# Opening of a mixture attention: first scores in the accumulator banks, one-hot transposes ahead of the values, selections beside their values

## The chip, the cores and the metric

One core of one Trainium2 chip runs the whole program. The metric is the device time of one execution in microseconds (us); less is better. TensorE (PE) does the matrix products, VectorE (DVE), ScalarE (ACT) and GpSimd (POOL) the elementwise work, SyncE (SP) issues nearly all DMA transfers.

## The reference

A small vision tower on 16 images of 38 tokens (608 tokens, width 256): patch embedding, a retention-like attention with 16 heads, a mixture attention, a third attention across the images, and an expert-choice MLP. Each stage adds to the hidden state after a layer norm. The change lies in the mixture attention (8 heads of 64, 8 experts), whose reference is, cut to its core:

```
gates = sigmoid(x @ w_gate)                        # token, head, expert
gm = one_hot(argmax(gates)) * gates                # one expert per token and head
values = einsum('bhne,ehdk,bnd->bhnk', gm, value_experts, x)
attn = softmax(causal(q * SCALE @ k.T))
out = einsum('bhij,bhjk->bhik', attn, values)
out = einsum('bhne,ehkd,bhnk->bhnd', gm, output_experts, out).sum(heads)
```

## The kernel before, in words

Everything is laid out with features on partitions and the 608 tokens in the free dimension, in two halves of 304 (HT). Heads are taken in pairs (128 features). The kernel computes a value for every expert and keeps the chosen one: for head pair c and expert e, `value(8c+e)` makes two PSUM tiles, one for each half, of six matmuls each (two blocks of the contraction, and three passes, since each fp32 operand is split into a high and a low part: lines 693 to 695 in the helper `three`). DVE copies the value of expert 0 into `vt` and then, for each further expert, overwrites the tokens that chose it (`copy_predicated`, L1864) under a mask `chosen[j]`. The masks come from the one-hot matrix of the gates. DVE makes it with tokens on partitions (L1812 to L1824), PE transposes it (`onehot_t`, L966), and from the transposed one a mask is made in either of two ways. For j = 0 to 3, `choose(j)` spreads it over 128 partitions with a bf16 matmul for each half (L919), and ACT copies it from PSUM (L1427). For j = 4 and up (FROM_PE = 4), SP writes the transposed rows to HBM once (L585) and reads each row back, broadcast to 64 partitions, two loads for each mask (`load_mask`, L571).

PSUM has eight banks. Four are the accumulators `acc` (also called `four`), which hold the output projection of a whole stage; the other four are the ring: each tile of `psum_order` takes the next bank, and PE may open it when the reader of the tile four places earlier has evacuated that. Readers count their evacuations on `act_evac` and `dve_evac`, PE its filled tiles on `tiles_filled`; all waits are derived from the one list.

The weights come in pieces through `raw` (3 slots). ACT makes the high part of a piece (`split(n)`, L1286), POOL the low part for pieces up to 15 (L2135), DVE from piece 16 (`low_part`, L1901). SP loads piece n when the low part of piece n-3 is done (L561). Pieces 11 and 12 are the values of the first head pair, 13 the q and k of the second pair, 14 its first values, 15 and 16 output experts and more values.

Every engine and every queue takes its instructions strictly in the written order. The opening is, on PE: `gate1`, `project1(0)` (q and k of the first head pair, four tiles), `score1(0, 0)` and `score1(0, 1)` (four score tiles: a bf16 matmul that puts in the causal mask, and small ones of q and k), `value(0)`, the two `onehot_t` tiles, `choose(0)` to `choose(2)`, `value(1)`; then a loop with c = -1 over e = 0 to 7: `choose(3)` and `value(2)` at e = 0, `value(3)` to `value(7)` at e = 1 to 5, and at e = 6 `project1(1)` and the transposes of the attention weights (L928). On ACT: the evacuations of q and k (L1416), split(12), split(13), four `exponential` (L1422; the exponential table is loaded before the first), split(14), the bf16 copy of the transposed one-hot (L1446), choose(0) to choose(2), split(15), then in the loop choose(3) and four `weight1` (L1435), which scale the attention weights. On DVE: four `score1` (row maximum and subtraction, L1834 and L1835), `value(0)`, the copies of the transposed one-hot rows (L1910), four `weights1` (row sums and reciprocals, L1843 to L1846), `value(1)`, then in the loop the values and `low_part(16)` at e = 2. `keep_busy` (L635) runs matmuls whose result nobody reads.

On SP the order around the change is this (L574 to L588; `15 + RAW - 1` is 17):

```
for n in range(16 + RAW):
    load_piece(n)                                  # n >= RAW: waits for lo_done >= n - RAW + 1
    ...
    if n == 15 + RAW - 1:
        sp.wait_ge(dve_evac, evacuated("onehot_t", 1))
        sp.dma_start(onehot_hbm[:, :], onehot_rows).then_inc(rows_written, 16)
        sp.wait_ge(rows_written, 16)
        for j in range(FROM_PE, MASKS):
            load_mask(j)
```

## Time and profile before

| | |
|---|---|
| time, median of 3 runs | 440.5 us (439.2 to 440.75) |
| profiled execution | 440.74 us, span 438.9 us |
| mean granted clock of PE | 0.957 |
| busy: PE, weight loads | 408.9 us (93%), 352.7 us (80%) |
| busy: DVE, ACT, POOL | 286.6 us (65%), 188.7 us (43%), 68.0 us (15%) |

The span goes from the first to the last instruction of the profiled execution. Busy time is summed over the whole program. A timeline row gives the start in us, the duration, the engine, the line, the operation with its output and input tensors, how many instructions were merged, and in brackets how long the engine had been idle before and what released it. All of `q1`, `prob1`, `chosen`, `onehot_rows` and others are cut from one tensor, so rows name it `region_x`; `ring` and `acc` are the PSUM banks. The granted clock is a share of 2.4 GHz; 0.50 is 1.2 GHz.

### The profile page before, as it was taken

The page shows a single profiled execution, that of the slowest core. Times are in us where ns is not written, and L with a number is a line of the kernel's source. Part 1 is how long each engine was busy: PE and PEld are TensorE (multiplying, and loading weights), DVE is VectorE, ACT ScalarE, POOL GpSimd, SP SyncE. Part 2 cuts the span into 40 slices and gives each one's busy share as a digit, 9 for nine tenths or more (in the row PEclk, how much of TensorE's full clock was granted, in tenths as well). Part 3 has the DMA queues.
Part 4 walks back from the last instruction along what each step waited for, and adds up shares of the span by engine and source line. Part 5 has one row for each costly group of instructions (what it writes and reads, how often), then busy time and mean ns, then how long its engine had stood idle before and what let it go on. Part 6 is the DMA issues. An engine that isn't in the chain of part 4 may idle for free.

```text
span 438.9 us, 8864 instructions
## 1 busy us (share of the span) xinstructions
PE 408.9 (93%) x3518; PEld 352.7 (80%) x3518; DVE 286.6 (65%) x579; ACT 188.7 (43%) x443; POOL 68.0 (15%) x67
## 2 busy tenths in 40 slices
PE   8999999999998998799999999998999979779997
PEld 5767878788887777598999999997886657669993
DVE  0495367757677957755995997797964986660112
ACT  1486576356675337714264244233123334203213
POOL 0244032413464103400002000000000220010000
PEclk9989899999999589689999999999999979999999
DMA  8826010101121000592363366363000000004812
GB/s 296 325 61 234 2 49 1 48 1 26 49 73 49 1 1 8 172 239 95 86 181 94 91 180 181 112 223 116 1 1 0 4 4 0 2 1 146 279 56 96
DMA packets 15401, 39.40 MB, mean 90 GB/s; under 512 B 2744, under 2 KB 3768, under 8 KB 15232
## 3 DMA queue, kind: packets, MB, share of 16 engines
q1 hardware_dynamic: 13776, 37.45, 27.4%
q10 hardware_dynamic: 1584, 1.38, 0.9%
q8 instruction: 28, 0.46, 0.4%
q14 instruction: 13, 0.11, 0.1%
HBM read 37.62 MB, written 1.20 MB: 88 GB/s over the span
## 4 chain that ended last, share of the span: by engine, by line
PE 76%; DVE 13%; ACT 6%; issue 3%; POOL 1%; DVEq 0%; ACTq 0%
PE ring L693 11%; PE ring L694 9%; PE ring L695 9%; PE acc L693 5%; PE acc L694 5%; PE acc L695 5%; PE ring L1176 4%; PE ring L1187 4%; PE ring L683 3%; ACT region_x L1359 2%; PE ring L670 2%; PE ring L831 2%; PE ring L748 2%; DVE region_x L1563 1%; PE acc L1086 1%
## 5 line engine op out<-in xcount | busy, mean ns | idle before, releaser
L693 PE MATMUL ring<-hn_hi,w_hi 128*128 128x304 f32 x256 | 83.7, 327 | 4.3 <-POOL w_lo L2135 1.7
L694 PE MATMUL ring<-hn_lo,w_hi 128*128 128x304 f32 x256 | 79.2, 309 | 0.0
L695 PE MATMUL ring<-hn_hi,w_lo 128*128 128x304 f32 x256 | 78.8, 308 | 0.0
L693 PEld LDWEIGHTS ring<-hn_hi,w_hi 128*128 128x128 f32 x256 | 49.8, 195 | 9.1 <-POOL w_lo L2135 3.7
L693 PE MATMUL acc<-act_hl,w_hi 128*128 128x304 f32 x160 | 50.6, 316 | 2.5 <-DVE act_hl L1733 1.6
L694 PEld LDWEIGHTS ring<-hn_lo,w_hi 128*128 128x128 f32 x256 | 49.9, 195 | 0.1
L695 PEld LDWEIGHTS ring<-hn_hi,w_lo 128*128 128x128 f32 x256 | 50.0, 195 | 0.0
L694 PE MATMUL acc<-act_hl,w_hi 128*128 128x304 f32 x160 | 49.7, 311 | 0.0
L695 PE MATMUL acc<-act_hl,w_lo 128*128 128x304 f32 x160 | 49.4, 309 | 0.0
L2135 POOL TENSOR_TENSOR w_lo<-raw,w_hi 128x1024 fp32r<-128x1024 f32 (+1 forms) x16 | 36.2, 2275 | 66.0 <-ACT w_hi L1286 65.9
L1893 DVE TENSOR_TENSOR act_hl<-region_x 128x1216 fp32r<-128x1216 f32 x32 | 44.9, 1420 | 0.3
L693 PEld LDWEIGHTS acc<-act_hl,w_hi 128*128 128x128 f32 x160 | 31.2, 195 | 3.6 <-issue 3.5
L1286 ACT ACTIVATE w_hi<-raw 128x1024 fp32r<-128x1024 f32 (+1 forms) x30 | 29.7, 1005 | 7.8 <-PE ring L695 4.4
L695 PEld LDWEIGHTS acc<-act_hl,w_lo 128*128 128x128 f32 x160 | 31.3, 196 | 0.0
L694 PEld LDWEIGHTS acc<-act_hl,w_hi 128*128 128x128 f32 x160 | 31.3, 196 | 0.0
L1864 DVE COPY_PREDICATED region_x<-region_x,ring 128x304 f32<-128x304 int32 x56 | 25.3, 495 | 6.5 <-PE ring L695 6.4
L1674 DVE SCALAR_TENSOR_TENSOR region_x<-region_x,ring 128x304 f32<-128x304 f32 x32 | 14.8, 470 | 19.5 <-ACT region_x L1327 19.5
L1359 ACT ACTIVATE region_x<-ring,region_x 114x114 f32<-114x114 f32 (+1 forms) x96 | 23.1, 365 | 4.2 <-DVE region_x L1674 3.1
L1422 ACT ACTIVATE region_x<-region_x 114x456 f32<-114x456 f32 (+1 forms) x16 | 7.2, 453 | 41.0 <-DVE region_x L1835 41.0
L2182 POOL TENSOR_TENSOR region_x<-region_x 128x320 f32<-128x320 f32 x8 | 5.8, 725 | 118.2 <-DVE region_x L1982 118.2
L2105 DVE COPY region_x<-ring 128x288 f32<-128x288 f32 x8 | 3.7, 458 | 29.7 <-PE ring L1187 29.7
L1327 ACT ACTIVATE region_x<-ring 128x304 f32<-128x304 f32 x32 | 13.4, 420 | 17.5 <-PE ring L695 17.4
(255 smaller groups left out, 782.8 us busy)
## 6 DMA issues: line engine op xcount, KB each, us to landing
raw<-in_pieces SPq DMA_DIRECT2D x26, 512.0 KB, 4.0
region_x<-onehot_rows SPq DMA_DIRECT2D x56, 152.0 KB, 3.8
region_x<-in_mlp SPq DMA_DIRECT2D x9, 512.0 KB, 4.7
raw<-in_mlp SPq DMA_DIRECT2D x7, 512.0 KB, 4.4
region_x<-in_patches SPq DMA_DIRECT2D x6, 288.0 KB, 5.7
csb<-in_csb SPq DMA_DIRECT2D x1, 1510.5 KB, 13.3
raw<-in_pieces SPq DMA_DIRECT2D x4, 256.0 KB, 3.0
out<-region_x SPq DMA_DIRECT2D x4, 256.0 KB, 2.0
```

What stands on the lines that cost most here:

```text
L693: mm(out, w[0][cols_w], x[0][cols_x], start=start, stop=False)
L694: mm(out, w[0][cols_w], x[1][cols_x], start=False, stop=False)
L695: return mm(out, w[1][cols_w], x[0][cols_x], start=False, stop=stop)
L1176: last = mm(p[:, i * n:(i + 1) * n], w_mlp[m % 6][:, at:at + 128], x_in[:, kc, e], start=(kc == 0), stop=(kc == KC - 1))
L1187: last = mm(p[:, mc * n:(mc + 1) * n], w_mlp[m % 6][:, at:at + 128], hid[(e - 1) % 2][:, f * n:(f + 1) * n], start=(f == 0), stop=(f == 3))
L1286: A(w_hi[:, n % SPLIT, 0:width], raw[:, n % RAW, 0:width], ACT.Copy).then_inc(hi_done, 1)
L1327: A(tanh_qk[i], bank(name, c, hf)[:, 0:HT], ACT.Tanh, scale=0.5).then_inc(tanh_done, 1)
L1359: last = A(decay[i][0:r, x * r:(x + 1) * r], bank("decay", c, i)[0:r, x * r:(x + 1) * r], ACT.Exp, bias=cum[0:r, gi, hd:hd + 1])
L1674: V.scalar_tensor_tensor(dst[:, hf * HT:(hf + 1) * HT], tanh_qk[i], 1.0, bank(name, c, hf)[:, 0:HT], ALU.add, ALU.mult).then_inc(dve_evac, 1)
L1864: V.copy_predicated(vt[:, half], chosen[j % MASKS][:, half].bitcast(I32), data).then_inc(dve_evac, 1)
L1893: V.tensor_tensor(act_hl[:, :, o:o + T], gout_hl, chosen[i % MASKS].unsqueeze(1).to_broadcast([128, 2, T]), ALU.mult).then_inc(masked, 1)
L2135: G.tensor_tensor(w_lo[:, n % SPLIT, 0:width], raw[:, n % RAW, 0:width], w_hi[:, n % SPLIT, 0:width].bitcast(F32), ALU.subtract).then_inc( ...
```

## The change

The four score tiles of the first head pair go to the accumulator banks, which are free between the output projection of the stage before and the first output expert; they drop out of the ring (`IN_ACC`, `RING_TILES`), and numbers of filled tiles are kept apart from ring places (`FILL_NO`). Two of the scores are read by DVE behind value(0) (`read_behind`), and PE gets one more wait before the first output expert, which overwrites the accumulators. The one-hot transposes go in front of value(0) on PE; ACT makes both copies of them, the bf16 one and the rows for HBM. choose(1) stands before value(1), and in the loop choose(2), choose(3) and choose(0) before value(2), value(3) and value(4). On ACT the exponential table is loaded ahead of the q and k evacuations, the exponentials and split(13) to split(15) are spread over the selections, and `weight1` moves to e = 2 to 5; on DVE `weights1` moves to e = 1 to 4 of the loop. On PE two `keep_busy` matmuls stand between the projections and the scores. SP's order stays; its wait for the one-hot rows names ACT.

```diff
--- before.py
+++ after.py
@@ -141,19 +141,18 @@
     project1(0)
     for i in range(4):
         add("dve", "score1", 0, i)
+    for hf in halves:
+        add("act", "onehot_t", hf)
     value(0)
-    for hf in halves:
-        add("dve", "onehot_t", hf)
-    for j in range(3):
-        choose(j)
+    choose(1)
     value(1)
     for c in range(-1, C1):
         for e in range(E0):
             if 0 <= c < C1 - 1 and e in (0, 2):
                 for i in halves:
                     add("dve", "score1", c + 1, e + i)
-            if c < 0 and e == 0:
-                choose(3)
+            if c < 0 and e < 3:
+                choose((2, 3, 0)[e])
             if c < C1 - 1 and e < E0 - 2:
                 value(E0 * (c + 1) + e + 2)
             if c == 0 and e == 5:
@@ -214,10 +213,25 @@
 
 
 PSUM_TILES = psum_order()
-TILE_NO = {name: i for i, (name, _) in enumerate(PSUM_TILES)}
+IN_ACC = {("score1", 0, i): i for i in range(4)}
+RING_TILES = [t for t in PSUM_TILES if t[0] not in IN_ACC]
+TILE_NO = {name: i for i, (name, _) in enumerate(RING_TILES)}
+FILL_NO = {name: i for i, (name, _) in enumerate(PSUM_TILES)}
 READ_NO = {}
 _counts = {"act": 0, "dve": 0}
-for _name, _reader in PSUM_TILES:
+READ_ORDER = list(PSUM_TILES)
+
+
+def read_behind(name, other):
+
+    tile = next(t for t in READ_ORDER if t[0] == name)
+    READ_ORDER.remove(tile)
+    READ_ORDER.insert(next(i for i, t in enumerate(READ_ORDER) if t[0] == other) + 1, tile)
+
+
+read_behind(("score1", 0, 3), ("val", 0, 1))
+read_behind(("score1", 0, 2), ("val", 0, 1))
+for _name, _reader in READ_ORDER:
     _counts[_reader] += 1
     READ_NO[_name] = (_reader, _counts[_reader])
 
@@ -507,13 +521,15 @@
 
         def filled(*name):
 
-            return TILE_NO[name] + 1
+            return FILL_NO[name] + 1
 
         def evacuated(*name):
 
             return READ_NO[name][1]
 
         def bank(*name):
+            if name in IN_ACC:
+                return four[IN_ACC[name]]
             return ring[TILE_NO[name] % RING]
 
         def last_use(n):
@@ -581,7 +597,7 @@
                                       ("out2", wout2), ("choice", choice3)):
                         load(name, dst)
                 if n == 15 + RAW - 1:
-                    sp.wait_ge(dve_evac, evacuated("onehot_t", 1))
+                    sp.wait_ge(act_evac, evacuated("onehot_t", 1))
                     sp.dma_start(onehot_hbm[:, :], onehot_rows).then_inc(rows_written, 16)
                     sp.wait_ge(rows_written, 16)
                     for j in range(FROM_PE, MASKS):
@@ -617,11 +633,13 @@
 
             def open_tile(*name):
 
-                n = next_tile[0]
-                assert PSUM_TILES[n][0] == name, (PSUM_TILES[n], name)
+                assert PSUM_TILES[next_tile[0]][0] == name, (PSUM_TILES[next_tile[0]], name)
                 next_tile[0] += 1
+                if name in IN_ACC:
+                    return four[IN_ACC[name]]
+                n = TILE_NO[name]
                 if n >= RING:
-                    before_it, reader = PSUM_TILES[n - RING]
+                    before_it, reader = RING_TILES[n - RING]
                     if reader == "act":
                         pe.wait_ge(act_evac, evacuated(*before_it))
                     else:
@@ -954,9 +972,9 @@
                     last.then_inc(tiles_filled, 1)
 
             project1(0)
+            keep_busy(2)
             for small in range(2):
                 score1(0, small)
-            value(0)
             pe.wait_ge(onehot_done, 1)
             for hf in range(2):
                 p = open_tile("onehot_t", hf)
@@ -965,9 +983,9 @@
                         o = t0 - hf * HT
                         last = nc.tensor.transpose(p[0:64, o:o + r], onehot[0:r, gi, :], ident[0:r, 0:r])
                 last.then_inc(tiles_filled, 1)
+            value(0)
             pe.wait_ge(onehot_bf_done, 2)
-            for j in range(3):
-                choose(j)
+            choose(1)
             value(1)
             for c in range(-1, C1):
                 for e in range(E0):
@@ -975,6 +993,7 @@
                         if c == 0 and e == 0:
 
                             pe.wait_ge(wo_added, 2)
+                            pe.wait_ge(dve_evac, evacuated("score1", 0, 3))
                         if c == C1 - 2 and e == 6:
                             weights_transposed(c + 1)
                             values_transposed(c + 1)
@@ -990,8 +1009,8 @@
                                 through_expert(c, e + 1, (hf,)).then_inc(half_filled, 1)
                     if 0 <= c < C1 - 1 and e in (0, 2):
                         score1(c + 1, e // 2)
-                    if c < 0 and e == 0:
-                        choose(3)
+                    if c < 0 and e < 3:
+                        choose((2, 3, 0)[e])
                     if c < C1 - 1 and e < E0 - 2:
                         value(E0 * (c + 1) + e + 2)
                     if c == 0 and e == 5:
@@ -1435,23 +1454,25 @@
                     last = A(p3[:, x], p3[:, x], ACT.Copy, scale=sum1[c % 2][0:r, 4 * i + x:4 * i + x + 1])
                 last.then_inc(prob1_done, 1)
 
+            nc.scalar.preload_act_table_set("exp_and_others")
             project1(0)
             split(12)
-            split(13)
-            for i in range(4):
-                exponential(0, i)
-            split(14)
             for hf in range(2):
                 act.wait_ge(tiles_filled, filled("onehot_t", hf))
-                A(onehot_t[0:64, hf * HT:(hf + 1) * HT], bank("onehot_t", hf)[0:64, 0:HT],
-                  ACT.Copy).then_inc(onehot_bf_done, 1)
-            for j in range(3):
-                choose(j)
-            split(15)
+                p = bank("onehot_t", hf)[0:64, 0:HT]
+                A(onehot_t[0:64, hf * HT:(hf + 1) * HT], p, ACT.Copy).then_inc(onehot_bf_done, 1)
+                A(onehot_rows[:, hf * HT:(hf + 1) * HT], p, ACT.Copy).then_inc(act_evac, 1)
+            exponential(0, 0)
+            choose(1)
+            exponential(0, 1)
+            split(13)
             for c in range(-1, C1):
                 for e in range(E0):
-                    if c < 0 and e == 0:
-                        choose(3)
+                    if c < 0 and e < 3:
+                        choose((2, 3, 0)[e])
+                    if c < 0 and 1 <= e < 3:
+                        exponential(0, e + 1)
+                        split(e + 13)
                     if 0 <= c < C1 - 1 and e < 4:
                         exponential(c + 1, e)
                     if c == 0 and e in (1, 3):
@@ -1460,8 +1481,8 @@
                             A(junk[:, :], dora_w[e // 2][:, kc, :], ACT.Square,
                               accum_out=fro[:, e - 1 + kc:e + kc]).then_inc(dora_sq, 1)
                             act.wait_ge(dora_sq, e + kc)
-                    if c < 0 and e < 4 or 0 <= c < C1 - 1 and 2 <= e < 6:
-                        weight1(c + 1, e if c < 0 else e - 2)
+                    if c < C1 - 1 and 2 <= e < 6:
+                        weight1(c + 1, e - 2)
                     if c < C1 - 1 and e == 6:
                         if c < 0:
                             project1(1)
@@ -1901,16 +1922,11 @@
                 V.tensor_tensor(w_lo[:, n % SPLIT, 0:width], raw[:, n % RAW, 0:width],
                                 w_hi[:, n % SPLIT, 0:width].bitcast(F32), ALU.subtract).then_inc(lo_done, 1)
 
-            for i in range(4):
-                score1(0, i)
+            score1(0, 0)
+            score1(0, 1)
             value(0)
-            for hf in range(2):
-                dve.wait_ge(tiles_filled, filled("onehot_t", hf))
-                dve.wait_ge(onehot_bf_done, hf + 1)
-                V.tensor_copy(onehot_rows[:, hf * HT:(hf + 1) * HT],
-                              bank("onehot_t", hf)[0:64, 0:HT]).then_inc(dve_evac, 1)
-            for i in range(4):
-                weights1(0, i)
+            score1(0, 2)
+            score1(0, 3)
             value(1)
             for c in range(-1, C1):
                 for e in range(E0):
@@ -1921,7 +1937,7 @@
                             score1(c + 1, e + i)
                     if c < C1 - 1 and e < E0 - 2:
                         value(E0 * (c + 1) + e + 2)
-                    if 0 <= c < C1 - 1 and 1 <= e < 5:
+                    if c < C1 - 1 and 1 <= e < 5:
                         weights1(c + 1, e - 1)
                     if c == 0 and e == 5:
                         dve.wait_ge(tiles_filled, filled("fro"))
```

## Rows read from the trace of the kernel before

**Rows 1.** The page's slices, 40 of 10.97 us: granted clock in tenths.
```profile
PEclk9989899999999589689999999999999979999999
```

**Rows 2.** View by stretches: length, busy us (instructions) per engine, granted clock, DMA share, GB/s.
```profile
151.40:155.95 4.55, 4.55 (x19) 4.50 (x19) 2.43 (x7) 0.76 (x2) 0.00 (x0) 0.50 0.00 0
176.00:180.00 4.00, 2.37 (x15) 1.33 (x14) 2.98 (x8) 3.61 (x10) 2.35 (x1) 0.99 0.62 210
180.00:184.00 4.00, 2.91 (x12) 2.04 (x10) 3.79 (x11) 2.43 (x7) 2.36 (x1) 0.50 0.63 174
184.13:190.20 6.07, 6.07 (x24) 6.07 (x25) 1.72 (x4) 2.02 (x8) 0.00 (x0) 0.50 0.69 177
190.20:197.10 6.90, 6.90 (x52) 6.90 (x51) 4.92 (x9) 1.56 (x3) 0.00 (x0) 1.00 0.91 237
```

**Rows 3.** PE's timeline through the opening.
```profile
170.52 0.59 PE L882 MATMUL ring<-csb 114*114 114x456 bf16 x2 [0.51 <-ACT region_x L1416]
172.29 0.50 PE L885 MATMUL ring<-region_x 64*76 64x76 f32 x8
...
175.72 0.69 PE L966 MATMUL ring<-cst,region_x 114*64 114x114 f32 x6
177.84 1.43 PE L919 MATMUL ring<-region_x,csb 64*128 64x304 bf16 x6 [1.43 <-ACT region_x L1446]
...
182.22 0.68 PE L919 MATMUL ring<-region_x,csb 64*128 64x304 bf16 x2
184.13 0.59 PE L693 MATMUL ring<-hn_hi,w_hi 128*128 128x304 f32 x1 [1.22 <-DVE region_x L1864]
...
190.27 0.30 PE L693 MATMUL ring<-hn_hi,w_hi 128*128 128x304 f32 x1
...
200.27 1.21 PE L928 MATMUL ring<-cst,region_x 114*114 114x114 f32 x12
```

**Rows 4.** ACT's timeline through the opening.
```profile
165.55 1.28 ACT L1409 ACT_TABLE_LOAD   x1
166.84 0.54 ACT L1409 ACTIVATE region_x<-ring 114x256 f32<-114x256 f32 x2
...
170.04 0.42 ACT L1416 ACTIVATE region_x<-ring 128x304 f32<-128x304 f32 x1 [0.40 <-PE ring L695]
...
175.90 0.33 ACT L1422 ACTIVATE region_x<-region_x 76x152 f32<-76x152 f32 x1 [0.24 <-DVE region_x L1835]
176.13 1.04 ACT L1286 ACTIVATE w_hi<-raw 128x1024 fp32r<-128x1024 f32 x1
177.08 0.71 ACT L1446 ACTIVATE region_x<-ring 64x304 bf16<-64x304 f32 x2
...
182.69 0.74 ACT L1427 ACTIVATE region_x<-ring 128x304 f32<-128x304 f32 x2 [1.57 <-PE ring L919]
```

**Rows 5.** POOL's timeline, the low part of piece 14.
```profile
177.25 2.35 POOL L2135 TENSOR_TENSOR w_lo<-raw,w_hi 128x1024 fp32r<-128x1024 f32 x1 [2.16 <-ACT w_hi L1286]
```

**Rows 6.** SP's queue: piece loads, the one-hot write, the first mask loads.
```profile
173.87 6.09 SPq L562 DMA_DIRECT2D raw<-in_pieces  x3
180.00 0.50 SPq L585 DMA_DIRECT2D onehot_rows<-region_x  x1
184.13 10.06 SPq L571 DMA_DIRECT2D region_x<-onehot_rows  x16
```

**Rows 7.** DMA issues, 172 to 200 us: count, KB each, median us to landing.
```profile
region_x<-onehot_rows SPq DMA_DIRECT2D x16, 152.0 KB, 3.6
```

**Rows 8.** DVE's timeline through the opening.
```profile
175.78 0.84 DVE L1860 COPY region_x<-ring 128x304 f32<-128x304 f32 x2
...
179.55 0.62 DVE L1843 TENSOR_REDUCE region_x<-region_x 114x4 f32<-114x456 f32 x1
...
191.30 0.50 DVE L1864 COPY_PREDICATED region_x<-region_x,ring 128x304 f32<-128x304 int32 x1 [0.32 <-PE ring L695]
...
192.53 1.21 DVE L1901 TENSOR_TENSOR w_lo<-raw,w_hi 128x1024 fp32r<-128x1024 f32 x1
```

## The prediction

> **What bounds the kernel now.** I read the page's slices first: TensorE (PE) has its full clock nearly everywhere, and one of the two dips, slices 17 and 18, lies in the opening of the mixture attention [rows 1]. The stretch view shows what the dip is. From 180.0 to 190.2 us the granted clock is 0.50, that is 1.2 GHz, and it follows a stretch (176 to 180) in which PE was busy for 2.37 of 4 us; from 190.2 it is 2.4 GHz again [rows 2]. The PE timeline tells why PE was thin before it fell: after the one-hot transposes at 175.72 it stood 1.43 us until 177.84, and at low clock it lost 1.22 us more before 184.13 [rows 3]. The ScalarE (ACT) timeline names the holder: the copy of the transposed one-hot to bf16 could start at 177.08 only, behind four exponentials and split(14), which ends at 176.13 + 1.04 = 177.17 (neighbouring ACT spans overlap a little) [rows 4]. At low clock 24 value matmuls took 184.13 to 190.27, 0.256 us each; the next 72 took 190.27 to 200.27, 0.139 each [rows 3]. So the opening costs 2.65 us in these two waits and, of 10.2 us at half clock with 1.22 of them idle, some 4.5 us in clock. PE sets the pace, and what follows 200.27 is PE at nearly full occupation, into which any shift is carried whole.
>
> **The change part by part, on PE.** The first scores go to the accumulators, so nothing waits for VectorE (DVE) to read them; keep_busy(2) lies beside the wait for the last key copy, which ends at 170.04 + 0.42 = 170.46 [rows 4], and costs nothing; without that cover it would be half a microsecond. Scores still start at 170.52 and issue until 172.29 + 0.50 = 172.8; the transposes (0.69) follow at once, to 173.5 [rows 3]. A value is 12 matmuls, 1.67 us. A choice of two bf16 matmuls is not shown alone at full clock; from above it is the 0.68 at low clock [rows 3], from below half of it; I take 0.35, as full clock holds here; at 0.68 the three choices ahead of split(14) would make everything behind it 1 us later. value(0) then ends at 175.15, choose(1) 175.5, value(1) 177.15, choose(2) 177.5, value(2) 179.2, choose(3) 179.55, value(3) 181.2, choose(0) 181.6, value(4) 183.3, value(5) 185.0. DVE has the same four scores and value(0) ahead of value(1) in another order: before they were done at 175.78 + 0.84 = 176.6 [rows 8], so value(1)'s first bank is free near 177.2, just ahead of value(2) at 177.5.
>
> **On ACT.** The exponential table load (1.28 for the one shown) moves in front of the q and k copies. The sigmoids end at 166.84 + 0.54 = 167.38, the load at 168.7, three copies of 0.42 at 169.9; the fourth starts at 170.04 as before [rows 4], so the load costs nothing, with 0.1 us to spare. DVE's two copies of the one-hot rows move to ACT; they are over near 174.7, beside value(0).
>
> **The queue it is moved past.** This is the step that decides. SP loads piece 17 before it writes the one-hot rows to HBM, and that load waits until pieces 0 to 14 have their low parts. In the trace POOL does piece 14 at 177.25 for 2.35, to 179.60, and SP's write goes out at 180.00: the third load, not the one-hot, let it go [rows 5, 6]. The first mask load goes out 4.13 later, at 184.13; the sixteen for masks 4 to 11 leave 0.63 apart (10.06 us for 16) and land after 3.6 [rows 6, 7], so mask 4 (two loads) was whole at about 184.63 + 3.6 = 188.2, 3 us before DVE wanted it at 191.30 [rows 8]. The change puts split(14) on ACT behind choose(3) and an exponential. choose(3)'s copies start at 179.5 and take 0.74, the exponential 0.33 and split(14) 1.04 [rows 4]: it ends at 181.6 instead of 177.17, 4.45 later. POOL, SP's load, write and masks follow by the same durations, so mask 4 is there at 192.65, and masks 5 to 7 at steps of 1.26.
>
> **What is late next.** DVE's value(4), filled by 182.5, stands until 192.65. The ring has four banks: value(5) still fits, value(6) needs value(4)'s first bank. So PE stops at 185.0 and goes on at 192.65 + 0.50 + 0.1 = 193.3, after eight idle microseconds. Behind value(4) DVE has weights1(0,1), now moved there (a reduction of 0.62 and two small operations, about 0.95), and the low part of piece 16 (1.21) [rows 8]: value(5)'s first half is read at 196.3, and value(7) cannot start before 196.35 at any clock. ACT has its weight1(0,1) behind the same chain, but needs nothing early there. value(6) at low clock takes 12 x 0.256 = 3.07, to 196.4: both chains meet. The clock rose 4.55 us after PE had restarted at 151.40, and 6.07 us after 184.13 [rows 2]. The middle, 5.3, gives 198.6: 8.6 matmuls of value(7) slow, the other 3.4 and project1(1)'s 24 at 0.139 (3.8 us), which ends at 202.4 where before it ended at 200.27 [rows 3]: +2.1. With 4.55 it is +1.8, with 6.07 +2.6, with no low clock at all +1.1 (196.35 + 36 x 0.139 = 201.35).
>
> **The rest of the edits.** Piece 16 is loaded after split(13) instead of at 175, but ACT wants it only after split(15) at about 183.7. The later mask loads end some 4 us later, long before their selections. The new wait of the first output expert is for a read that DVE ends near 177, and the output experts come behind 200.27. Taking choose(0) last costs nothing: mask 0 is first used by the output side, behind 200.27 too. All these I take at 0; one bank handover missed or won among them is a half's selection, 0.50 either way [rows 8].
>
> **Sum.** The profiled execution took 440.74 (span 438.9 and 1.84 around it): 442.8 by the sum. It lies 0.24 above the median of the three runs, 440.5, so I forecast 442.5.
>
> **Rivals.**
> C, the gain arrives: if the masks did not bind, PE would run on from 185.0: two values and project1(1), 48 x 0.139 = 6.7, end at 191.7, 8.6 earlier: 431.9. For it speaks that the two waits and the low clock of [rows 2, 3] do go from the opening; against it that SP's order is untouched and POOL's end of piece 14 gated the write already. It needs mask 4 by 184, so split(14) 4 us earlier than before.
> B, slower: the clock falls already in the opening, before value(2). The scores and transposes (170.5 to 173.5) are small matmuls and might not hold it. Values 1 and 2 would then cost 3.07 each instead of 1.67, split(14) and with it mask 4 come 2.8 later, and the end +4.9: 445.4. It decides if the clock falls before 179. Against it: before, the same scores and a thinner stretch after them kept 0.99 until 180 [rows 2].
> E, the loss and the gain cancel: the clock does not fall in the wait, or mask 4 lands up to 1 us earlier: 440.5 to 441.6, say 441.0. Against the first speaks that 1.43 us of idle with thin work had been enough before.
> D, the moved table load holds ACT for as long again. Its 0.1 us of spare is gone, the fourth key copy, the scores and all of the chain to mask 4 move 1.2: 443.7. Against it: a sigmoid starts at 166.84, the moment its load (165.55, 1.28) ends [rows 4].
> The Trainium skill speaks for D: ScalarE: Activation LUTs, "What ACT_TABLE_LOAD costs", puts a drain of about 1.38 us beside a load of 1.28 whenever the set is changed, 2.66 in all. By it the sum would be some 1.3 higher; the trace has the load's 1.28 and shows no drain behind it.
>
> **How the numbers follow.** Chances: my forecast A (441.6 to 443.6) 0.58, E 0.17, B 0.12, C 0.07, D 0.06. A measurement of this kernel can tell about 0.5% from no change, 2.2 us, so "slower" begins at 442.7, almost on my forecast. A gives 0.32 to no change and 0.26 to slower; E goes to no change less 0.01, B and D to slower, C and that 0.01 to faster: faster 0.08, same 0.48, slower 0.44. The range leaves out C and most of B: 439.5 to 444.9.
>
> **What would show it.** Right: the one-hot copies on ACT at 173 to 175; split(14) on ACT ending near 181.6; SP's one-hot write near 184.4 and the first mask load near 188.5; a hole on PE from 185 to 193 that ends on DVE's value(4), with a low clock behind it; the transposes of the attention weights at 201 to 203. Wrong: the write going out before 181, or no hole. Then C holds, and my reading of what gates SP was the mistake. A clock of 0.50 before 179 would be B.

## The result, and the profile after

The changed kernel takes 442.31 us (median of 20 runs, 439.82 to 444.44), the kernel before 439.3 us (median of 20 runs beside them, 435.65 to 441.92). The ratio is 1.0073, with a 95% interval of 1.0049 to 1.0096: 2.2 to 4.2 us slower. That is more than the 0.5% that I called the measurement's grain, though the interval's lower end, 0.49%, only touches it. I had forecast 442.5. Ratios and intervals, here and below, are taken over the runs and are not the quotient of two medians; runs more than 1.5% above the fastest of their kernel (three of e1's 12, two of the 23 of before beside e5 to e8) are left out of them.

The profiled execution took 440.54 us, no more than the 440.74 of before. Two executions of one kernel differ by as much as the change is worth, so times are compared by many runs, and the traces by the segment that the change touches. I take it from the first scores on PE to the transposes of the attention weights: 170.52 to 200.27 before [rows 3], 168.95 to 200.35 after. It grew from 29.75 to 31.40 us. What lies ahead of it ran 1.57 us earlier in this execution; three profiled executions of the kernel before start the segment anywhere from 168.91 to 172.25.

The page of after: the span, and the granted clock in 40 slices. Of the opening's two dips in [rows 1], slices 17 and 18, slice 17 has its full clock now, and slice 18 is lower than it was.

```profile
span 438.7 us, 8865 instructions
...
PEclk9989999999999599959999999999999979999999
```

The segment in one row, first before and then after, and behind that after's parts: length, busy us and instructions of PE, weight loads, DVE, ACT and POOL, granted clock, DMA share, GB/s.

```profile
170.52:200.27 29.75, 25.97 (x162) 23.14 (x163) 18.25 (x41) 15.29 (x35) 8.31 (x4) 0.83 0.60 169
```

```profile
168.95:200.35 31.40, 24.31 (x163) 21.77 (x164) 16.17 (x39) 14.86 (x36) 8.38 (x4) 0.84 0.51 147
176.00:183.90 7.90, 7.90 (x54) 6.96 (x52) 4.20 (x8) 5.70 (x15) 4.57 (x3) 1.00 0.29 75
183.90:191.23 7.33, 0.24 (x3) 0.03 (x1) 0.64 (x2) 1.01 (x2) 1.11 (x1) 0.66 0.55 173
191.23:196.50 5.27, 5.27 (x21) 5.27 (x22) 5.06 (x16) 2.00 (x7) 0.00 (x0) 0.50 0.87 241
196.50:200.35 3.85, 3.85 (x30) 3.85 (x30) 0.76 (x2) 1.72 (x5) 0.00 (x0) 1.00 0.84 245
```

The work of PE is the same (162 and 163 records). Before, 25.97 of 29.75 us were busy, so 3.78 idle; after, 24.31 of 31.40, so 7.09 idle. The change took 1.66 us of busy time away, for less of it is at half clock, and gave 3.31 of idle time back: +1.65. The second row of after's shows what was meant: from 176 to 183.9 PE is busy without a gap at full clock, where [rows 2] had 2.37 of 4 us, and then the clock at 0.50. The third row shows where it went: 7.33 us with nearly nothing on any engine. The fourth is the half clock behind it.

PE's timeline of after (start, us, engine, line, operation, merged instructions, idle before and its releaser):

```profile
168.95 0.59 PE L900 MATMUL acc<-csb 114*114 114x456 bf16 x2
...
173.51 0.43 PE L937 MATMUL ring<-region_x,csb 64*128 64x304 bf16 x2
...
175.73 0.43 PE L937 MATMUL ring<-region_x,csb 64*128 64x304 bf16 x2
...
183.84 0.30 PE L713 MATMUL ring<-hn_hi,w_lo 128*128 128x304 f32 x1
191.23 0.59 PE L711 MATMUL ring<-hn_hi,w_hi 128*128 128x304 f32 x1 [7.09 <-DVE region_x L1885]
...
196.60 0.30 PE L711 MATMUL ring<-hn_hi,w_hi 128*128 128x304 f32 x1
...
200.35 1.21 PE L946 MATMUL ring<-cst,region_x 114*114 114x114 f32 x12
```

No wait stands between the scores and the end of value(5) at 183.84 + 0.30. The waits of 1.43 and 1.22 us of [rows 3] are gone, and one of 7.09 us has come, which DVE ends. The chain of waits through that hole (start, us, what; each step released the next):

```profile
182.70 0.33 SPq L578
...
183.07 3.85 DMA onehot_rows<-region_x
...
186.94 0.46 SPq L587
...
187.44 3.06 DMA region_x<-onehot_rows
...
190.59 0.51 DVE region_x L1885
...
191.23 0.59 PE ring L711
```

PE waits for DVE's selection of value(4), and that for mask 4, whose second load lands at 187.44 + 3.06 = 190.50. The mask loads wait for SP, which waits 3.85 us for the one-hot write to end; and the write went out only behind a piece load at 182.70. SP's queue over the same time, and POOL's low parts of pieces 14 and 15:

```profile
172.31 10.72 SPq L578 DMA_DIRECT2D raw<-in_pieces  x3
183.07 0.51 SPq L601 DMA_DIRECT2D onehot_rows<-region_x  x1
186.94 10.05 SPq L587 DMA_DIRECT2D region_x<-onehot_rows  x16
```

```profile
180.27 4.75 POOL L2151 TENSOR_TENSOR w_lo<-raw,w_hi 128x1024 fp32r<-128x1024 f32 x2 [3.33 <-ACT w_hi L1305]
```

SP stood from 172.31 to 183.03 on loads, the third of them waiting for POOL's piece 14 (180.27 plus half of 4.75 is 182.65). In [rows 6] the same three loads took 6.09 us. POOL waited for ACT, whose timeline of after is this:

```profile
165.27 0.54 ACT L1428 ACTIVATE region_x<-ring 114x256 f32<-114x256 f32 x2
165.83 1.28 ACT L1457 ACT_TABLE_LOAD   x1
167.13 1.05 ACT L1435 ACTIVATE region_x<-ring 128x304 f32<-128x304 f32 x3
...
172.56 0.42 ACT L1464 ACTIVATE region_x<-ring 64x304 f32<-64x304 f32 x1
...
178.29 0.74 ACT L1446 ACTIVATE region_x<-ring 128x304 f32<-128x304 f32 x2 [1.49 <-PE ring L937]
...
179.14 1.05 ACT L1305 ACTIVATE w_hi<-raw 128x1024 fp32r<-128x1024 f32 x1
```

The transposed one-hot was there from 172.98 (172.56 + 0.42 for the second copy). The write could have left at 173; it left at 183.07, because split(14) now stands on ACT behind the copies of choose(3) (the row at 178.29) and an exponential: it ends at 180.19, and in [rows 4] it ended at 177.17. DVE's timeline shows the other end of the chain:

```profile
190.59 0.88 DVE L1885 COPY_PREDICATED region_x<-region_x,ring 128x304 f32<-128x304 int32 x2 [7.89 <-DMA region_x<-onehot_rows]
...
192.31 1.22 DVE L1922 TENSOR_TENSOR w_lo<-raw,w_hi 128x1024 fp32r<-128x1024 f32 x1
193.45 0.88 DVE L1885 COPY_PREDICATED region_x<-region_x,ring 128x304 f32<-128x304 int32 x2
```

### The profile page after: what moved, and what is told of

Its sections match the earlier page's. It is cut to its first block, busy times and chain, and to the rows that moved or that the text cites. A ratio compares the mean times of both kernels' runs of the same rounds, so it can differ in the third digit from the quotient of the medians.

```text
span 438.7 us, 8865 instructions
## 1 busy us (share of the span) xinstructions
PE 405.7 (92%) x3520; PEld 350.5 (80%) x3520; DVE 284.5 (65%) x577; ACT 189.4 (43%) x445; POOL 68.1 (16%) x67
## 3 DMA queue, kind: packets, MB, share of 16 engines
q10 hardware_dynamic: 1584, 1.38, 0.9%
## 4 chain that ended last, share of the span: by engine, by line
PE 75%; DVE 11%; ACT 6%; issue 3%; POOL 2%; DMA 2%; SPq 0%; DVEq 0%; ACTq 0%
PE ring L711 10%; PE ring L712 9%; PE ring L713 9%; PE acc L711 5%; PE acc L712 5%; PE acc L713 5%; PE ring L1195 4%; PE ring L1206 4%; PE ring L701 3%; ACT region_x L1378 2%; PE ring L688 2%; PE ring L849 2%; PE ring L766 2%; POOL w_lo L2151 2%; DVE region_x L1584 1%
## 5 line engine op out<-in xcount | busy, mean ns | idle before, releaser
L712 PE MATMUL ring<-hn_lo,w_hi 128*128 128x304 f32 x256 | 78.3, 306 | 0.0
L713 PE MATMUL ring<-hn_hi,w_lo 128*128 128x304 f32 x256 | 77.9, 304 | 0.0
L713 PEld LDWEIGHTS ring<-hn_hi,w_lo 128*128 128x128 f32 x256 | 49.1, 192 | 0.0
L1885 DVE COPY_PREDICATED region_x<-region_x,ring 128x304 f32<-128x304 int32 x56 | 25.2, 495 | 11.1 <-DMA region_x<-onehot_rows 7.9
L1305 ACT ACTIVATE w_hi<-raw 128x1024 fp32r<-128x1024 f32 (+1 forms) x30 | 29.8, 1004 | 3.4 <-DMA raw<-in_pieces 3.3
L1454 ACT ACTIVATE region_x<-region_x 114x114 f32<-114x114 f32 (+1 forms) x48 | 14.7, 369 | 21.6 <-DVE region_x L1867 21.6
```

The source lines that it names most:

```text
L712: mm(out, w[0][cols_w], x[1][cols_x], start=False, stop=False)
L713: return mm(out, w[1][cols_w], x[0][cols_x], start=False, stop=stop)
L1305: A(w_hi[:, n % SPLIT, 0:width], raw[:, n % RAW, 0:width], ACT.Copy).then_inc(hi_done, 1)
L1454: last = A(p3[:, x], p3[:, x], ACT.Copy, scale=sum1[c % 2][0:r, 4 * i + x:4 * i + x + 1])
L1885: V.copy_predicated(vt[:, half], chosen[j % MASKS][:, half].bitcast(I32), data).then_inc(dve_evac, 1)
```

## The experiments

My theory: the change does shorten the opening, and the loss is one thing only, the one-hot write held in SP's queue behind the load of piece 17, which waits through POOL for split(14) on ACT. The rivals: that the loss is in the clock, in DVE's chain behind the masks (weights1 and the low part of piece 16), or in the selections and copies that were moved. "Segment" below is the stretch defined above, from each run's profile. The kernels of one batch shared their runs of the kernel before, whose medians were 440.74 (e1 to e4), 440.43 (e5 to e8) and 440.59 (e9, e10 and the repeats).

| kernel | median us (runs) | ratio to before, 95% | segment us |
|---|---|---|---|
| after | 442.31 (20) | 1.0073 [1.0049, 1.0096] | 31.40 |
| e1_early_splits | 436.84 (12) | 0.9899 [0.9854, 0.9945] | 24.64 |
| e2_masks_first | 437.09 (12) | 0.9914 [0.9882, 0.9945] | 24.58 |
| e3_busy_hole | 440.61 (12) | 1.0012 [0.9976, 1.0047] | 30.38 |
| e4_both | 434.41 (6) | 0.9863 [0.9816, 0.9910] | 22.91 |
| e5_low_later | 433.66 (6) | 0.9867 [0.9818, 0.9916] | 23.38 |
| e6_scores_in_ring | 436.14 (12) | 0.9928 [0.9889, 0.9966] | 25.11 |
| e7_choices_together | 433.83 (6) | 0.9877 [0.9830, 0.9924] | 22.44 |
| e8_before_late_split | 443.22 (12) | 1.0076 [1.0039, 1.0113] | 31.79 |
| e9_low_last | 432.82 (6) | 0.9823 [0.9783, 0.9863] | 21.68 |
| e10_low_last_together | 434.17 (6) | 0.9847 [0.9813, 0.9882] | 21.72 |
| b2, b3: before again | 439.92, 439.28 (1 each) | | 28.56, 29.76 |

**e1_early_splits.** The changed kernel with split(13) and split(14) on ACT right behind split(12); everything else stays.

```diff
             split(12)
+            split(13)
+            split(14)
             for hf in range(2):
...
-            split(13)
...
-                        split(e + 13)
+                        if e == 2:
+                            split(15)
```

> Only ACT's order is changed: split(13) and split(14) stand right behind split(12), in the 1.8 us in which ACT waits for the one-hot transposes. Theory T (the opening gained on PE, and the late mask loads took it back): POOL ends piece 14 near 176 instead of 182.6, the one-hot write goes out near 176.3, mask 4 lands near 183.9 instead of 190.6, the hole of 7.1 us on PE shrinks to about 1.5, and the time falls by 6 to 8 us below the changed kernel: 434 to 436.5, ratio to the kernel before 0.985 to 0.994. Rival R1 (the hole is DVE's: weights1 and the low part of piece 16, which now stand behind value(4), hold the ring): mask 4 comes early, but value(5) on DVE and the end move by less than 2 us: 440 to 442. Rival R2 (the half clock after the hole is most of the loss, and any hole brings it): a hole of 1 to 2 us stays, the clock falls all the same, gain 3 to 4 us.

SP's queue, PE's two waits in the opening, and DVE's wait for mask 4:

```profile
178.61 0.51 SPq L601 DMA_DIRECT2D onehot_rows<-region_x  x1
183.49 10.05 SPq L587 DMA_DIRECT2D region_x<-onehot_rows  x16
```

```profile
187.99 0.38 PE L711 MATMUL ring<-hn_hi,w_hi 128*128 128x304 f32 x1 [1.53 <-DVE region_x L1887]
...
190.84 0.38 PE L711 MATMUL ring<-hn_hi,w_hi 128*128 128x304 f32 x1 [0.95 <-DVE region_x L1887]
```

```profile
187.35 0.88 DVE L1887 COPY_PREDICATED region_x<-region_x,ring 128x304 f32<-128x304 int32 x2 [3.33 <-DMA region_x<-onehot_rows]
```

The write leaves 7.33 us behind the first scores (171.28) instead of 14.12. The hole of 7.09 us shrinks to 1.53, with 0.95 more at value(7), and the clock stays at 1.00, so both rivals fail: the hole went with the masks. The segment is 6.76 us shorter than after's, and the kernel 1.0% faster than before (the median, 436.84, lies a little above the 434 to 436.5 that I had expected). What the change lost is won back by the place of two splits in ACT's order. DVE still waits for mask 4, so the masks bind here too, only less.

**e2_masks_first.** The same cause taken at its other end: ACT's order stays as changed, and SP writes the one-hot rows ahead of piece 17's load and loads the masks at once.

```diff
-                if n == 15 + RAW - 1:
+                if n == 14 + RAW - 1:
                     sp.wait_ge(act_evac, evacuated("onehot_t", 1))
```

> Only SP's order is changed: the one-hot write and the mask loads 4 to 11 stand in front of the load of piece 17, so they wait for POOL's piece 13 (done near 177) and not for piece 14 (182.6); ACT, DVE and PE keep the changed kernel's order. Theory T: write near 177.4, mask 4 near 185 instead of 190.6, the hole on PE about 1.5 us, time 4 to 7 us below the changed kernel: 435.5 to 438.5. Rival R1 (DVE's own chain behind value(4) holds the ring, not the masks): less than 2 us. Rival R2 (the load of piece 17, now some 8 us later, near 191, is missed by split(17) at 202): no gain, or slower.

SP's first mask loads:

```profile
183.43 10.05 SPq L587 DMA_DIRECT2D region_x<-onehot_rows  x16
```

The first mask load leaves at +12.15 us after the first scores (171.28), against +12.21 in e1 and +17.99 in after; the segment is 24.58, the same as e1's 24.64. Two edits that share nothing but the moment of the masks give the same time. So in this segment the late split and its POOL work cost nothing by themselves; only what stands behind it in SP's queue does. Behind the segment e2 pays a little, as its second rival had it in part: piece 17 is loaded behind the masks, ACT waits 1.41 us for it (at 199.22), and PE's scores of the second head pair start 34.37 us behind the first ones, against 33.71 in e1.

**e8_before_late_split.** The other direction: the kernel before, with nothing of the change but its late split.

```diff
-            split(14)
...
-            split(15)
...
                         choose(3)
+                        split(14)
+                        split(15)
```

> The kernel BEFORE, with nothing of the change but the suspected cost: split(14) and split(15) stand behind choose(3) on ACT. The one-hot copies come 1 us earlier on ACT for it. Theory T: POOL ends piece 14 near 186 instead of 179.6, mask 4 lands near 194.5 instead of 188.2, DVE's value(4), wanted at about 190.3, waits 4 us, and with the low part behind it value(7) opens near 197: 1 to 4 us slower than before, ratio 1.002 to 1.009. Rival (the order of ACT's splits is free, as it is off PE's path): 1 us faster than before.

SP's one-hot write, and the stretches of the hole and behind it (columns as above):

```profile
184.50 0.51 SPq L585 DMA_DIRECT2D onehot_rows<-region_x  x1
```

```profile
187.00:193.00 6.00, 0.42 (x5) 0.21 (x3) 0.65 (x2) 0.00 (x0) 0.00 (x0) 0.77 0.54 167
193.00:197.00 4.00, 4.00 (x16) 4.00 (x17) 3.13 (x6) 0.00 (x0) 0.00 (x0) 0.50 0.82 237
```

The whole loss appears in the old kernel: a ratio of 1.0076, as after's 1.0073, a PE hole of 5.58 us, the half clock behind it, and a segment of 31.79. While the masks bind, the rest of the change nets to about nothing.

**e3_busy_hole.** The changed kernel with 32 matmuls that nobody reads on PE ahead of value(6), to fill the hole. It tells the clock's part of the loss from that of the wait.

```diff
                         choose((2, 3, 0)[e])
+                    if c < 0 and e == 4:
+                        pe.wait_ge(dve_evac, evacuated("score1", 0, 3))
+                        keep_busy(32)
```

> The changed kernel with 32 matmuls that nobody reads (512 columns, bf16, into an accumulator bank that is free there) in front of value(6), where PE waits for the masks: PE's work in the hole, nothing else. Theory T: the masks land as before, but PE keeps 2.4 GHz, value(6) takes 1.67 us instead of 3.07; value(7) then waits for DVE's chain (value(4), weights1, low part, value(5)) until about 194, so 1 to 1.5 us are won: 440.8 to 441.3. Rival R2 (the half clock is most of the loss): 2.5 us or more. Rival R3 (the clock costs nothing here, DVE's chain alone sets the end): no change within 0.5 us.

The stretch from 181 to the end of the wait, and the one behind it:

```profile
181.00:191.20 10.20, 9.85 (x54) 5.74 (x53) 2.05 (x5) 3.39 (x8) 3.81 (x2) 1.00 0.51 140
191.20:199.10 7.90, 6.95 (x48) 6.73 (x49) 5.72 (x17) 3.64 (x11) 0.00 (x0) 1.00 0.82 235
```

The clock is 1.00 throughout, and the masks are as late as in after (first load +17.91, after +17.99). The segment falls from 31.40 to 30.38 only: the half clock behind the hole costs 1.0 us of it (1.2 from PE's restart on, which comes 0.17 later here). It is no more, since value(7) has to wait for DVE at any clock (0.95 us here). The median, 440.61, can't be told from that of the kernel before.

**b2_before_again, b3_before_again.** The kernel before, unchanged, to see how much its segment varies.

> The kernel before, unchanged, for another profiled execution: its times spread from 435.5 to 442.3, the changed kernel's from 439.8 to 444.4, and the one profile of before had half clock from 180.0 to 190.2. Theory K (in some executions of before PE's clock does not fall in the opening, or rises sooner, while in the changed kernel the hole of 7 us always brings it down): first scores to transposes of the weights between 25 and 29.75 us, and the shorter the higher the mean granted clock in it. Rival (the spread comes from ahead of the opening): 29.5 to 30 us again.

> The kernel before once more, for a third profiled execution. Theory K: 25 to 29.75 us from the first scores to the transposes of the weights, in step with the clock. Rival: 29.5 to 30 us, with the difference of the total times ahead of 170 us or behind 200 us.

b3 repeats the profile of before (29.76; waits of 1.43 and 1.24, half clock from about 178.3 to 188.6). In b2 the first wait was the same, but the clock stayed at 1.00 behind it. It fell only at about 186.3, behind the second wait, was half for the stretch of the last row, and came back while the values ran:

```profile
179.57 1.43 PE L919 MATMUL ring<-region_x,csb 64*128 64x304 bf16 x6 [1.42 <-ACT region_x L1446]
...
185.85 0.38 PE L693 MATMUL ring<-hn_hi,w_hi 128*128 128x304 f32 x1 [2.48 <-DVE region_x L1864]
```

```profile
186.30:189.70 3.40, 3.40 (x16) 3.40 (x15) 1.00 (x2) 0.44 (x2) 0.00 (x0) 0.50 0.55 154
```

Its second wait was longer (2.48), the segment 28.56. So before has a segment of 28.6 to 29.8 by where the clock falls, and after's 31.40 stands 1.6 to 2.8 above. Theory K holds for the segment, but not for the whole: b2 took 439.92 us and b3 439.28, for b2's segment started 3.3 us later (172.25 and 168.91). Between these three executions the start of the segment differs more (by 3.3 us) than its length (by 1.2).

**e4_both.** e1's order on ACT, and on SP the write ahead of two of the loads (pieces 16 and 17), with the masks behind them as in the changed kernel.

```diff
-                if n == 15 + RAW - 1:
+                if n == 13 + RAW - 1:
                     sp.wait_ge(act_evac, evacuated("onehot_t", 1))
                     sp.dma_start(onehot_hbm[:, :], onehot_rows).then_inc(rows_written, 16)
+                if n == 15 + RAW - 1:
                     sp.wait_ge(rows_written, 16)
```

> e1 (split(13) and split(14) early on ACT) and besides on SP the one-hot write in front of the loads of pieces 16 and 17, with the mask loads behind them as in the changed kernel. Theory T: write near 173, mask loads from 177, mask 4 near 180.6, before DVE wants it at 181.6; no wait for a mask is left, value(7) waits about 1 us at most for DVE's low part of piece 16, and project1(1) ends 8 to 9 us earlier than in the changed kernel: 433 to 434.5, ratio to the kernel before 0.985 to 0.99. Rival R1: as e1, under 2 us. If the masks were not the last thing late, e4 is no faster than e1.

SP's queue, and DVE's timeline at value(4) and where the next wait is made:

```profile
175.16 0.51 SPq L601 DMA_DIRECT2D onehot_rows<-region_x  x1
175.71 2.67 SPq L578 DMA_DIRECT2D raw<-in_pieces  x2
178.58 10.12 SPq L587 DMA_DIRECT2D region_x<-onehot_rows  x16
```

```profile
184.68 0.90 DVE L1888 COPY_PREDICATED region_x<-region_x,ring 128x304 f32<-128x304 int32 x2 [0.83 <-PE ring L714]
...
187.15 1.23 DVE L1925 TENSOR_TENSOR w_lo<-raw,w_hi 128x1024 fp32r<-128x1024 f32 x1
188.29 0.87 DVE L1888 COPY_PREDICATED region_x<-region_x,ring 128x304 f32<-128x304 int32 x2
```

The loads run while the write does, and the first mask load leaves at +7.5 us. DVE still waits 0.83 us for mask 4: the row names PE, but PE had filled the first half of value(4) by 183.8, and in e5 and e9, which are the same up to there, the row names the mask load (0.50 and 1.06 us). This wait holds no bank that PE wants. One wait of PE is left, 0.98 us ahead of value(7): DVE does the low part of piece 16 (1.23) before it reads value(5). Segment 22.91, 6.8 us under the 29.75 of before.

**e6_scores_in_ring.** e4 with the first scores in the ring again, read by DVE in the old order: what the accumulator banks are worth.

```diff
-IN_ACC = {("score1", 0, i): i for i in range(4)}
+IN_ACC = {}
...
-            score1(0, 0)
-            score1(0, 1)
+            for i in range(4):
+                score1(0, i)
```

> e4 with the first part of the change undone: the four scores of the first head pair lie in the ring again, and DVE reads all four ahead of value(0). The transposes of the one-hot then wait for DVE's read of scores 0 and 1, value(0) for scores 2 and 3. Theory T: the transposes come 1 to 2 us later, value(0) about 2, all of it on PE's path: 1.5 to 2.5 us above e4, 436 to 437; first scores to transposes of the weights 24.4 to 25.4 us. Rival (the scores' place costs nothing, since later waits take it up): within 0.5 us of e4.

PE's waits ahead of value(0):

```profile
172.10 0.42 PE L983 MATMUL ring<-cst,region_x 114*64 114x114 f32 x3 [0.88 <-DVE region_x L1857]
173.21 0.45 PE L983 MATMUL ring<-cst,region_x 114*64 114x114 f32 x3 [0.69 <-DVE region_x L1857]
173.87 0.38 PE L710 MATMUL ring<-hn_hi,w_hi 128*128 128x304 f32 x1 [0.20 <-DVE region_x L1857]
```

The segment is 2.2 us longer than e4's, and these waits are 1.77 of it: the transposes and value(0) take banks that DVE must empty first. The median is 1.7 us higher (of another batch, and the intervals overlap), so the size rests on the traces, one of each.

**e7_choices_together.** e4 with choose(0) to choose(2) together ahead of value(1), as in the kernel before.

```diff
-            choose(1)
+            for j in range(3):
+                choose(j)
             value(1)
```

> e4 with the last part of the change undone: choose(0) to choose(2) stand together ahead of value(1) and choose(3) ahead of value(2), on PE and ACT, as in the kernel before. Theory T: the third choice and value(1) wait for ACT's copies of 0.37 us each through the ring of four banks; PE loses 1 to 2 us: 435.2 to 436.5. Rival (four banks are enough for three choices): within 0.5 us of e4. If the clock falls in these waits, some 2 us more.

The loss that I expected for it did not come: segment 22.44, a little under e4's, and the same median within the intervals. Putting each selection next to its values is worth nothing that these runs show.

**e5_low_later and e9_low_last.** e4 with piece 16 (its high part on ACT and its low part on DVE) one place later in the loop, as shown, or three (`5:` instead of `3:`).

```diff
-SPLITS1 = {-1: {2: (16,), 6: (17,)}, ...
+SPLITS1 = {-1: {3: (16,), 6: (17,)}, ...
```

> e4, and the split of piece 16 (ACT's high part, DVE's low part of 1.2 us) one selection later, behind value(5) instead of behind value(4). In e4 PE still stood 0.98 us ahead of value(7), on DVE's value(5), which had this low part in front. Theory T: that wait goes, value(7) follows value(6) at once, 0.8 to 1 us below e4: 433.3 to 433.7, from the first scores to the transposes of the attention weights 21.9 to 22.1 us instead of 22.91. Rival: the low part only moves in front of value(6) and PE waits there or in project1(1) by as much: no change.

> e4, and the split of piece 16 (ACT and DVE) behind value(7), the last selection of the opening, where DVE stood idle for 3.7 us in e4 before the transposed values came. In e5 it stood behind value(5), and the wait had only moved from value(7) into the projections. Theory T (DVE's 1.2 us costs nothing only where no ring bank waits behind it): no wait of PE over 0.3 us is left between the first scores and the transposes of the attention weights, 21.8 to 22.1 us instead of e4's 22.91, time 433.2 to 433.8. Rival: ACT's high part of the piece now stands ahead of the q and k copies and holds PE there: no change against e4.

e5 only moves the wait, as its rival said: the low part now stands before another selection, DVE waits 0.87 us ahead of it for ACT's high part, and PE's wait stands later, at 191.19 instead of 188.93:

```profile
191.19 0.38 PE L712 MATMUL ring<-hn_hi,w_hi 128*128 128x304 f32 x1 [1.47 <-DVE region_x L1888]
```

Its median, 433.66, lies where theory T had it, but that is no sign for T: the ratio (0.9867) is that of e4 (0.9863), and the segment is 0.47 us longer.

In e9 the low part stands behind the last value, where no bank of the ring waits for DVE. The segment of e9 in one row:

```profile
171.14:192.82 21.68, 21.68 (x162) 19.35 (x163) 15.52 (x39) 14.54 (x36) 8.38 (x4) 1.00 0.76 206
```

PE is busy for 21.68 of 21.68 us at a clock of 1.00. In this order of the matmuls no wait and no half clock is left to take away. Against it, before lost 3.78 us to waits and 25.97 − 21.68 = 4.29 us of busy time, most of it to the half clock, 8.07 in all. The time fell by 1.77% (1.4 to 2.2%), the median by 7.8 us. This kernel beats the one before, and the one after too, though that ran in another batch (its fastest run took 439.82 us, the slowest of e9 435.44).

**e10_low_last_together.** e9 with e7's edit, in case the last wait had hidden what the selections' places are worth.

> e9 with the choices together as in e7, which took 22.44 us from the first scores to the transposes of the weights (e4: 22.91) and was not slower than e4. Theory T' (the place of the choices is free once the masks are early): equal to e9 within 0.5 us, 433 to 433.8. Rival (the choices beside their values save PE's waits of about 0.4 us): 0.3 to 0.5 us above e9.

Segment 21.72 against 21.68, and ratios whose intervals overlap: it had hidden nothing that these runs show. (The median is 434.17, a little above the 433 to 433.8 that I had expected.)

## Why the prediction was right, point by point

Times from the first scores, so that what ran ahead of them drops out:

| step | predicted | measured |
|---|---|---|
| value(5) ends, PE stops | +14.5 | +15.2 |
| split(14) ends on ACT | +11.1 | +11.24 |
| one-hot write leaves | +13.9 | +14.12 |
| first mask load leaves | +18.0 | +17.99 |
| mask 4 whole, DVE's value(4) | +22.1 | +21.64 |
| PE goes on with value(6) | +22.8 | +22.28 |
| clock back at 1.00, after restart | 5.3 | 5.3 |
| attention weights' transposes | +31.9 | +31.40 |

- **The queue.** The step that decided, SP's load of piece 17 gating the write, held on both sides: in the trace (the chain above) and in e1, e2 and e8, which take it away twice and put it alone into the old kernel.
- **Choices.** I took 0.35 for one; its two matmuls take 0.36 from start to start (173.51 to 173.87). But the step from one choice to the next, with a value of 12 between, is 2.22 (173.51 to 175.73), not 1.67 + 0.35: the matmuls on either side of a choice start later than 0.139 apart. From the start of choose(1) to the end of choose(0) it makes 7.03 instead of 6.45, and this 0.58 is most of the 0.7 by which value(5) ended later. It costs nothing, as PE then waits anyway.
- **Masks.** I had the landing at 3.6 us from [rows 7]; the second load of mask 4, which the chain shows, took 3.06, and 3.3 is the median of after's sixteen. This is most of the 0.5 by which PE restarts earlier than predicted, and it is carried through to the end.
- **The half clock.** The stretch of 0.50 in after ends at 196.5, 5.3 us behind the restart, the middle that I took. Its own price I put at 2.1 − 1.1 = 1.0 us; e3, without it, is 1.02 shorter (1.2 from the restart on).
- **Behind the restart.** That low clock and DVE's weights1 and low part would meet at value(7) held: DVE had read value(5)'s first half near 193.95, and PE came to value(7) at 194.41.
- **Rival B** (the clock falls in the opening) is refuted: 1.00 up to 183.9.
- **Rival E** needed the clock to hold in the wait, or the masks up to 1 us earlier. The first did not come. (I held against it that 1.43 us of idle had been enough before. That was so in before and b3, but not in b2.) The second came by half: mask 4 was 0.5 us earlier, which is the 0.5 between +31.9 and +31.40.
- **Rival D** is refuted: the table load ends at 165.83 + 1.28 = 167.11, the next copy starts at 167.13, and the fourth copy, which waits for PE, at 168.48. The Trainium skill (ScalarE: Activation LUTs, "What ACT_TABLE_LOAD costs") gives a drain of about 1.38 us beside the load. This trace has 0.02 us between the operation before and the load (165.27 + 0.54 = 165.81) and 0.02 between the load and the next, and so disagrees.
- **Rival C**, the gain arrives, is what e4 and e9 build: of the 8.6 us that it named, e9 gives 8.07 in the segment. Its condition was named too mildly. In e1 split(14) ends 4.3 us earlier than before (+2.35 against +6.65), but POOL makes three low parts one behind the other and ends piece 14 only 2.15 us earlier (+6.93 against +9.08), and DVE has mask 4 at +16.07, where C needs +13.5. It took the write ahead of the loads as well, in e4, to have mask 4 at +13.5, and the low part of piece 16 out of the way, in e9, to take PE's last wait.

Where it was off: the size. I had +2.1 us on the profiled execution and called "no change" (0.48) a little likelier than "slower" (0.44); it was slower, by 3.0 between the medians. That 442.5 and 442.31 lie so close is luck: two errors cancel. The kernel before, at 439.3 in the 20 runs beside it, was 1.2 us faster than the 440.5 of the three runs I started from (in the later batches it took 440.4 to 440.7), and the change cost 0.9 us more than I had. The term that was small is in part the segment of before: the one profile that I had lies at the long end of the three (29.75, 29.76, 28.56). Taken from their mean, 29.36, after's is 2.0 longer. What is left between that and 3.0 was not settled: one profiled execution of after and three of before cannot tell it, and the interval reaches down to 2.2.

## What to carry to other kernels

An instruction that is moved later on one engine holds up all that waits for it in in-order queues, and those queues hold up work that has nothing to do with it: here a weight piece's split on ACT held, through POOL and a load on SP, the write of a matrix that had been ready for ten microseconds. Before moving a step, follow its result to the queue where it is waited for and read what stands behind that wait. And when the bound moves, take the next wait away as well: the same change is worth +0.7% with the write held (after), −1.4% with it free (e4), and −1.8% when the next engine's long operation stands where no bank waits for it (e9).

## What the runs showed of the hardware that I had not expected

- PE holes of 1.53 us (e1), 1.47 (e2) and 1.47 (e5), with dense matmuls before them, left the granted clock at 1.00. Holes of 1.43 in before and b3, with thin work around them [rows 2, 3], were followed by 0.50 about 2 us behind them. But the same hole with the same work around it in b2 (1.42) was not: the clock stayed at 1.00 there until it fell behind the hole of 2.48. So neither the length of a hole nor the work around it decides alone, and what else does is open.
- The one-hot write took from 3.4 us (e4) over 3.7 (e8), 3.8 (after) and 4.1 (before) to 4.9 (e1), from issue to landing, for the same bytes. What makes the difference was not isolated.
